# Two layers of attention and mixture of experts: the first layer's expert blocks and its attention steps, interleaved or one after the other

### Which function is being tuned?

```python
x = L0_attn_x                                            # (4, 256, 256) float32
xn = layernorm(x)                                        # no scale, no shift
x = x + attention0(xn) + moe0(xn)
xn = layernorm(x)
x = x + attention1(xn) + moe1(xn)
return x

def attention0(x):                                       # 32 query heads, 8 key heads, head size 8
    q, k, v = rope(x @ Wq), rope(x @ Wk), x @ Wv         # k, v repeated 4 times over the heads
    scores = where(causal, q @ k.T / sqrt(8), -max)
    return (softmax(scores) @ v) @ Wo

def moe0(x):                                             # t = x as 1024 rows of 256
    weights, indices = top_k(softmax(t @ gate_w.T), 2)   # 16 experts, inner size 176
    y = sum over experts e of swiglu(t, w1[e], w3[e], w2[e]) * w_e
    return y + swiglu(t, sw1, sw3, sw2)                  # shared expert, inner size 352

def attention1(x):                                       # 16 query heads, 8 key heads, head size 16
    q, k, v = x @ Wq.T + bq, x @ Wk.T + bk, x @ Wv.T + bv
    q, k = rotate(q), rotate(k)
    features(z) = [sin(p), cos(p)] / 4  with  p = (z / |z|) @ R.T
    kv = einsum('bhsf,bhsd->bsfd', features(k), v)       # a sum over the heads of one position
    out = einsum('bhsf,bsfd->bhsd', features(q), kv)
    return out.reshape(b, s, 256) @ Wo.T + bo

def moe1(x):                                             # 16 experts, inner size 128, top 2 by logits + bias
    scores = softmax(logits); the two chosen are scaled to sum 1
    return sum over experts of c_e * ((silu(x @ Wu[e]) * (x @ Wg[e])) @ Wd[e]) + shared expert (inner size 256)
```

### What was edited?

All 32 expert blocks of the first layer now run ahead of its attention steps, with four buffers for the rows in place of two; the maxima of the first four steps of batch 1 are taken inside blocks 20 to 26. The 32 attention steps follow, with the maxima 12 steps ahead in banks of their own. The causal mask of the weights is no longer two matmuls with `maskk` ahead of the exponent (those lines are gone from `scores`) but two `affine_select` on GpSimd behind it, and the copy of the current values moves from VectorE to GpSimd. Inside the steps of batch b + 1 run the gather, the output projection, the layernorm and the logits of batch b, and in those of batch b + 2 its q, k, v, rotation and angles. What the last batches leave, the router and the trigonometry come behind the loop. The loads of the stacked queries and keys, of the second layer's weights and the copies of rows (VectorE to ScalarE) are moved to fit, and a number of tiles share other memory than before.

```diff
-RING = (2, 4)
+RING = (4, 4)
+LEAD = 4
+EARLY = (20, 22, 24, 26)
+SIDE = 4
...
+        def greatest_bank(n):
+            return 4 if n < G0 + LEAD else 0
+
+        def nmT_bank(b):
+            return 3 if b else 7
+
...
-            sp.wait_ge(sh_h[0], 2 * len(SCH0))
-            sp.wait_ge(ones_ready, 2)
-            load_stack(sp, 1)
-
-            sp.wait_ge(sh_y, NT)
-            sp.wait_ge(ones_ready, 3)
-            load_stack(sp, 2)
-            for b in range(B):
-                batch_steps(sp, b, step0)
-                if b == 0:
-
-                    sp.wait_ge(main_done, G0 * 2)
-                    load_stack(sp, 3)
-            store(0, NBLK - 1, RING[0] - 1)
+            def stack_part(b, pk, keys_only=False, queries_only=False):
+
+                r = pk * PARTS * HD0
+                if not keys_only:
+                    sp.dma_start(qs[b][r:r + PARTS * HD0, :, :].rearrange("p h t -> p (h t)"),
+                                 q_dram[:, :, b, :, :].rearrange("a d h t -> (a d) (h t)")).then_inc(stack_in[b], 16)
+                if not queries_only:
+                    sp.dma_start(ks[b][r:r + PARTS * HD0, :, :].rearrange("p g t -> p (g t)"),
+                                 k_dram[pk, :, b, :, :].rearrange("d g t -> d (g t)").unsqueeze(0).broadcast_to([PARTS, HD0, G0 * S]))\
+                        .then_inc(stack_in[b], 16)
+
+            for j in range(NBLK):
+                reload(0, j, j % RING[0])
+                if j == 4:
+                    sp.wait_ge(sh_y, NT)
+                    sp.wait_ge(ones_ready, 3)
+                if j in (4, 7, 10):
+                    stack_part(1, (j - 4) // 3)
+                store(0, j, j % RING[0])
+
+
+            sp.wait_ge(blk_Y[0], NBLK)
+            for pk in range(PARTS):
+                stack_part(2, pk)
+            sp.dma_start(wqkv1, a["wqkv1"]).then_inc(wqkv1_in, 16)
+            for pk in range(PARTS):
+                stack_part(3, pk, queries_only=True)
+
+            sp.wait_ge(main_done, 2 * G0)
+            for pk in range(PARTS):
+                stack_part(3, pk, keys_only=True)
+            sp.dma_start(w_in[1], a["w_in1"]).then_inc(moe_w_in[1], 16)
+
+            sp.wait_ge(main_done, 2 * 2 * G0)
+            sp.dma_start(sh_in[1], a["sh_in1"]).then_inc(sh_w_in[1], 16)
+            sp.dma_start(sh_out[1], a["sh_out1"]).then_inc(sh_w_in[1], 16)
 
             sp.wait_ge(main_done, 2 * 3 * G0)
-            for dst, src in ((wqkv1, "wqkv1"), (sh_in[1], "sh_in1"), (sh_out[1], "sh_out1")):
-                sp.dma_start(dst, a[src]).then_inc(w1_in, 16)
-            sp.wait_ge(blk_Y[0], NBLK)
-
-            for i in range(NT):
-                sp.wait_ge(yg_in[i], 16 * TOP)
-            sp.dma_start(w_in[1], a["w_in1"]).then_inc(moe_w_in[1], 16)
             sp.dma_start(w_out[1], a["w_out1"]).then_inc(moe_w_in[1], 16)
...
+            def allowed(s, k):
+
+                for n, half in enumerate((0, TPB)):
+                    pool.wait_ge(exp_done, s * 2 + 1 + n)
+                    if s or n:
+                        pool.wait_ge(masked, s * 2 + n)
+                    w = pr[k][:, half * R0 * P:(half + 1) * R0 * P].rearrange("p (h q) -> p h q", h=R0)
+                    nc.gpsimd.affine_select(out=w, in_=w, pattern=[[0, R0], [1, P]], compare_op=ALU.is_ge, fill=0.0, base=0,
+                                            channel_multiplier=-1).then_inc(masked, 1)
+
+            def current(b, g):
+
+                s = b * G0 + g
+                if s == 1:
+                    pool.wait_ge(vcur_ready, 1)
+                if s >= 2:
+                    pool.wait_ge(pv_done, s - 1)
+                nc.gpsimd.tensor_copy(vcur[:, s % 2, :, 0:VROW], vext[:, b * TPB:(b + 1) * TPB, g, :]).then_inc(vcur_ready, 1)
+
+            def gather_part(n):
+
+                i, k = n // TOP, n % TOP
+                if n == 0:
+                    pool.wait_ge(blk_T[0], NBLK)
+                    for r in range(RING[0]):
+                        pool.wait_ge(y_stored[r], 16 * TURNS)
+                if i >= SIDE and k == 0:
+                    pool.wait_ge(combined[0], i - SIDE + 1)
+                gather(0, i, [k])
+
+            at = {s: n for n, s in enumerate([*range(2, 10), *range(15, 19), *range(23, 27)])}
+            for s in range(NBLK):
+                b, g = s // G0, s % G0
+                current(b, g)
+                allowed(s, s % 2)
+                if s in at:
+                    gather_part(at[s])
+                if b and g == 5:
+                    deviations(1, (b - 1) * TPB, b * TPB)
+            deviations(1, NT - TPB, NT)
...
-            def step0(b):
-                def body(s, g, k, turn):
-                    gated(0, s, I0)
-                    if opens(g, b):
-                        maxima(b)
-                    if later(s, 1):
-                        drawn(s - 1)
-                        result(0, *before(s, k, turn, RING[0]))
-                    weigh(s, k)
-                return body
-
             maxima(0)
-            for b in range(B):
-                batch_steps(act, b, step0(b))
-            drawn(NBLK - 1)
+
+            def rows(l, j):
+
+                act.wait_ge(blk_T[l], j + 1)
+                if l == 0 and j:
+
+                    act.wait_ge(blk_H[0], j)
+                activate(xgT[:], bank(0, D).rearrange("p (c t) -> p c t", c=DC), ACT.Copy).then_inc(blk_xT[l], 1)
+
+            rows(0, 0)
+            for j in range(NBLK):
+                gated(0, j, I0)
+                if j + 1 < NBLK:
+                    rows(0, j + 1)
+                if j:
+                    result(0, j - 1, (j - 1) % RING[0], (j - 1) // RING[0])
             result(0, NBLK - 1, RING[0] - 1, NBLK // RING[0] - 1)
...
+            for s in range(NBLK):
+                b, g = s // G0, s % G0
+                weigh(s, s % 2)
+                ahead(b, g, 0)
+                if s:
+                    drawn(s - 1)
+                ahead(b, g, 1)
+            i = NT - TPB
+            drawn(NBLK - 1)
+            shared(1, SCH1, [0])
+            squared(i - 2)
+            attn_out(B - 1)
+            turned_out(i - 2)
+            squared(i - 1)
+            angles_out(i - 2)
+            turned_out(i - 1)
+            angles_out(i - 1)
+            shared(1, SCH1, [1])
+            xT_pair(B - 1)
...
-            def step0(b):
-                def body(s, g, k, turn):
-                    if later(s, 1):
-                        hidden(s - 1)
-                    if follows(s, 1):
-                        rows(s + 1)
-                    gated(0, s, I0)
-                    if b + 1 < B:
-                        greatest(s + G0, g)
-                    if later(s, 1):
-                        normalise(s - 1)
-                    values(b, s, g, k)
-                return body
-
-            rows(0)
-            for b in range(B):
-                batch_steps(dve, b, step0(b))
-                if b + 1 < B:
-                    maxima(b + 1)
+
+            for j in range(NBLK):
+                if j:
+                    hidden(j - 1)
+                gated(0, j, I0)
+                if j in EARLY:
+                    greatest(G0 + EARLY.index(j), EARLY.index(j))
             hidden(NBLK - 1)
...
+            def ahead(b, g, point):
+
+                i, o = (b - 1) * TPB, (b - 2) * TPB
+                if b >= 2:
+                    if (g, point) == (0, 0):
+                        biased(o)
+                    if (g, point) == (0, 1):
+                        biased(o + 1)
+                        rotate(o)
+                    if (g, point) == (1, 0):
+                        rotate(o + 1)
+                if b >= 1:
+                    if (g, point) == (4, 0):
+                        add_pair(b - 1)
+                        combine(0, i)
+                    if (g, point) == (4, 1):
+                        combine(0, i + 1)
+                    if (g, point) == (5, 0):
+                        measured(b - 1)
+                    if (g, point) == (6, 1):
+                        normalised(1, [i])
+                        normalised(1, [i + 1])
+                    if (g, point) == (7, 1):
+                        logits_out(b - 1)
+
+            for s in range(NBLK):
+                b, g = s // G0, s % G0
+                n = s + G0 + LEAD
+                if s >= 2:
+                    normalise(s - 2)
+                if n < NBLK:
+                    greatest(n, n % G0)
+                    if n % G0 == G0 - 1:
+                        maxima(n // G0)
+                if s == 0:
+                    dve.wait_ge(w1_in, 112)
+                ahead(b, g, 0)
+                ahead(b, g, 1)
+            i = NT - TPB
+            normalise(NBLK - 2)
+            biased(i - 2)
+            biased(i - 1)
+            normalise(NBLK - 1)
+            shared(1, SCH1, [0])
+            rotate(i - 2)
+            add_pair(B - 1)
+            combine(0, i)
+            combine(0, i + 1)
```

(208 more changed lines are left out.)

349 lines of the change are left out of this document (168 added, 181 removed).

### What does the profiler show before the change?

One profiled execution on the slowest core, in us unless ns is written; L12 is line 12 of the kernel. 1 busy time (PEld: TensorE's weight loads), 2 busy tenths in 40 slices (PEclk: granted clock), 3 DMA queues, 4 the chain that ended last, 5 costly groups with the idle time before them and its releaser, 6 DMA issues.

```text
span 540.7 us, 8266 instructions
## 1 busy us (share of the span) xinstructions
PE 414.6 (77%) x2728; PEld 270.4 (50%) x2728; DVE 340.0 (63%) x817; ACT 179.0 (33%) x415; POOL 146.9 (27%) x149
## 2 busy tenths in 40 slices
PE   3977889128999299999999996588577666666794
PEld 2633457015666166666666655344343444444562
DVE  4567848304566055665563324785776899999935
ACT  2242420003444134444445552122134444444310
POOL 2237100100000000000000006700560677777674
PEclk9997899658999599999999999587699999999998
DMA  8973766650113401111111105391121233444264
GB/s 292 432 320 133 158 165 133 127 120 32 51 40 81 91 32 48 41 44 50 50 42 53 50 30 184 89 404 53 58 98 39 68 97 100 108 108 103 74 180 142
DMA packets 53827, 61.10 MB, mean 113 GB/s; under 512 B 21505, under 2 KB 49538, under 8 KB 53026
## 3 DMA queue, kind: packets, MB, share of 16 engines
q1 hardware_dynamic: 49577, 51.26, 32.0%
q0 software_dynamic: 3072, 8.39, 4.7%
q10 hardware_dynamic: 1136, 0.92, 0.6%
HBM read 39.51 MB, written 20.84 MB: 112 GB/s over the span
## 4 chain that ended last, share of the span: by engine, by line
PE 45%; DVE 16%; DMA 12%; POOL 11%; issue 9%; ACT 3%; SPq 3%; ACTq 1%; POOLq 0%; DVEq 0%
PE ps L1325 7%; PE ps L1340 6%; PE ps L1248 5%; POOL stack L546 5%; PE ps L1425 4%; DMA xg<-xg_scratch 4%; PE ps L1408 4%; PE ps L1274 4%; POOL big L573 3%; DMA k_parts<-xg 3%; PE ps L1407 3%; DVE xnb L1197 2%; DMA xnb<-nmT 2%; DVE dots L1191 2%; PE ps L1374 2%
## 5 line engine op out<-in xcount | busy, mean ns | idle before, releaser
L546 POOL DMA_INDIRECT stack<-yg_scratch,slot x32 | 31.0, 970 | 239.5 <-DMA yg_scratch<-yb 230.7
L1325 PE MATMUL ps<-wreg,xgT 128*128 x256 | 80.6, 439 | 0.6 <-ACT xgT L792 0.6
L945 DVE COPY xgT<-ps 128x256 f32<-128x256 f32 x32 | 13.6, 424 | 92.2 <-PE ps L1325 91.4
L1340 PE MATMUL ps<-wreg,hT 88*128 (+1 forms) x192 | 55.8, 400 | 2.0 <-ACT hT L787 0.5
L573 POOL TENSOR_TENSOR big<-wreg 128x384 f32<-128x384 f32 x32 | 41.2, 1290 | 37.6 <-DVE dots L1191 20.9
L1325 PEld LDWEIGHTS ps<-wreg,xgT 128*128 128x128 f32 x256 | 45.1, 196 | 10.2 <-issue 2.3
L539 POOL DMA_INDIRECT xg_scratch<-xnb,slot x32 | 33.5, 1047 | 49.4 <-DVE slot L901 40.2
L1332 PE MATMUL ps<-const,hh 128*88 128x128 f32 (+1 forms) x96 | 22.9, 294 | 27.7 <-DVE hh L956 27.2
L1318 PE MATMUL ps<-const,xg 128*128 128x128 f32 x128 | 25.5, 282 | 22.7 <-issue 17.9
L1274 PE MATMUL ps<-xnb,front 128*128 128x512 f32 (+1 forms) x80 | 38.0, 625 | 2.5 <-DVE wreg L933 2.5
L1010 DVE TENSOR_REDUCE nm<-ps 128x4 f32<-128x1024 f32 x32 | 38.9, 1217 | 0.4 <-PE ps L1381 0.4
(11 more groups left out here) (186 smaller groups left out, 819.9 us busy)
## 6 DMA issues: line engine op xcount, KB each, us to landing
xg<-xg_scratch SPq DMA_DIRECT2D x64, 128.0 KB, 2.2
yg_scratch<-yb SPq DMA_DIRECT2D x64, 128.0 KB, 1.7
wreg<-in_w_in SPq DMA_DIRECT2D x1, 5632.0 KB
xg_scratch<-yb SPq DMA_DIRECT2D x1, 4096.0 KB, 19.1
wreg<-in_w_in SPq DMA_DIRECT2D x1, 4096.0 KB, 12.4
wreg<-in_w_out SPq DMA_DIRECT2D x1, 2816.0 KB
stack<-q_parts SPq DMA_DIRECT2D x6, 384.0 KB
wreg<-in_w_out SPq DMA_DIRECT2D x1, 2048.0 KB, 16.9
```

Source lines behind the costliest of these rows:

```text
L546: nc.gpsimd.indirect_dma_start(out=results[:, i, k, :], out_offset=None, in_=yg_dram[l], in_offset=bass.IndirectOffsetOnAxis(ap=slot[l][:, ...
L1325: last = mm(bank(1, 2 * width), xgT[:, c, :], w_in[l][:, bass.ds(e, 1), c, :].rearrange("p e n -> p (e n)"), start=c == 0, stop=c == DC - 1)
L1340: last = mm(bank(3, D), hT[0:kp, k, :], w_out[l][:, bass.ds(e, 1), k, :].rearrange("p e n -> p (e n)"), start=k == 0, stop=k == kc - 1)
```

### How fast was the old version?

| | before |
|---|---|
| median of 3 runs | 539.55 us (537.44 to 547.94) |
| the profiled execution's own time | 542.45 us |
| its span in the profile | 540.7 us |
| mean granted TensorE clock | 0.917 |
| PE busy | 414.6 us, 77% |
| DVE busy | 340.0 us, 63% |
| ACT busy | 179.0 us, 33% |
| POOL busy | 146.9 us, 27% |
| chain that ended last, shares by engine | PE 45%, DVE 16%, DMA 12%, POOL 11%, issue 9% |

### What was predicted before the run?

Before: an empty start, 32 joint steps bound by TensorE, a serial front. After: blocks to 205 us, attention to 333, about 55 us serial, products near 388 instead of 419.76, rest unchanged: 506 us, between 490 and 525.

### Did it help?

Run time went down by 1.4%.

The changed kernel took 532.04 us (median of 4, 530.26 to 532.35) against 539.61 us (median of 4) before, a ratio of 0.986 with a 95% interval of 0.981 to 0.990: 1.4% faster, which by the mark of 2% isn't counted as faster, and about a quarter of the gain forecast. The profiled execution took 532.35 us, with a span of 530.6 us and a mean granted clock of 0.906. In a second measurement the ratio was 0.988 (0.982 to 0.994). The granted clock of the changed kernel varied more there than that of the one before: its ten executions had a median of 537.77 us, from 525.66 us at a mean granted clock of 0.926 to 547.74 us at 0.874, while the thirteen of the kernel before had clocks of 0.903 to 0.928 and a median of 542.40 us.

The account below looks back on a forecast made before the run.

Parts of the forecast that it names:

- The empty start: Wait of 22.65 us from 104.91 us behind a load of rows; blocks start near 105 us, removing some 22 us.
- Blocks of 3.0 us: First layer's 32 expert blocks, about 3.0 us each alone; with four early maxima 100 us, to 205 us.
- Attention steps of 4.0 us: The 32 attention steps after the blocks, front's work included: 4.0 us each, 128 us in all, to 333 us.
- The serial front of the second layer cut from 93.5 to about 55 us: First gather to first attention product: about 55 us stays serial, so products start near 388 us instead of 419.76.
- Taking the mask off TensorE: Attention steps lose two mask matmuls, about 0.4 us a step, leaving TensorE 2.9 us a step.
- The strongest way to the other side: GpSimd becomes the chain between exponent and values: step 5.5 us, kernel 553 us; slower by over 2% had chance 0.06.

### Why was the prediction wrong?

The forecast was 506 us, 32 to 35 us less than before; the kernel took 532.04 us, 7.6 us less. The direction was right and the size wrong by a factor of four. The front below is the serial part of the second layer ahead of its first attention product. Point by point:

- The empty start, forecast to give some 22 us: right. The four loads of rows go ahead of the stack loads, and the first up projection starts at 103.75 us in place of 128.3, 24.5 us earlier.
- Blocks of 3.0 us, ending near 205 us: a little long. The blocks ran 2.76 us each alone and were done at about 199 us.
- Attention steps of 4.0 us, 128 us in all: too small by 2 to 16 us. From the last block's down projection to the last values it's 137.3 us in one profile of the changed kernel, 130.3 us in another, and up to 143.5 us in three more whose edits lie behind this stage. The forecast saw GpSimd's masks as the danger; TensorE waited 3.7 us for them in total. It did not see two other things. The stacks of batch 2 now lie where the expert weights were, so they are loaded only after the last block, and TensorE stood 4.3 us for them in one profile and 8.5 us in the other. And the granted clock from 300 to 340 us was 0.83 in the first profile and 1.00 in the second, which reached the last values 6.1 us earlier though it had the longer wait. The blocks ended 6 us early and the steps took 9 us too long, so the last values came at 335.25 us where the forecast had 333: the two misses nearly cancelled, which is luck.
- The serial front of the second layer cut from 93.5 to about 55 us: **this is the step that failed.** It's 75 us in both profiles of the changed kernel, 20 us more, and that's nearly all of the miss: products start at 410.36 us, not at 388. The forecast took the 55 us from the pieces of the chain before without a breakdown, and had no term for what the new order makes the engines wait for. In the new order VectorE first multiplies the shared expert's last two units and only then reduces the angles. It waits 7.6 us for these units from TensorE and ScalarE, and the range reduction starts 9 us after VectorE is done with what it needs (396.56 and 387.6 us). With that product moved behind the range reduction, the front was 8.7 us shorter and the kernel took 525.3 us (ratio 0.965). With the last tile's q, k and v also computed ahead of the transposes of the tile before it, the stretch around them was 5.6 us shorter, 1.6 of it because they ran at the full clock, the front was 61.2 us and the kernel 520.21 us (ratio 0.955); that run also moved the first shared unit behind the last batch's output projection, and what this brought isn't separated. Filling TensorE's waits in the front with matmuls that nobody reads, and nothing else, made the front 4.2 us shorter: so much at least is the half clock. The order thus accounts for some 14 of the 20 us by two experiments and the clock for some 4 by a third. These may overlap, all together weren't tried, and at least 2 us stay open.

The main cause of the measured outcome is thus this: the change removes 24.5 us of empty start and 22.4 us of the serial front, and pays 37.6 us for it between them, because 32 block steps (95 us) and 32 attention steps with the front's work (137 us) take longer one after the other than the joint steps took (194 us), which kept TensorE busy and from 220 to 330 us at the full clock. In the attention steps the clock was 0.87 on average. The gain on the front would be about 36 us but for the waits that the new order of the in-order engines put into it; 3.3 us of that came back behind it, where the rows of the first expert block were then late.

One part of the forecast was priced right and still brought nothing that the time shows. Taking the mask off TensorE was put at 0.4 us a step. With the mask put back on TensorE an attention step without other work took 3.32 us in place of 2.88, but the kernel took 534.85 us (ratio 0.985), the same within the intervals. The granted clock was 1.00 from 240 to 340 us with it. With the masks on GpSimd TensorE has 2.71 us to wait for VectorE's rotation near 308 us, in place of 1.53 us, and in five of six profiles the clock fell to half right behind that wait. In the sixth it held, and the stage took 130.3 us against 138.4 us with the mask on TensorE: at the same clock the moved mask is worth 8 us. So the saving is real and is given back where the clock falls. That unloading TensorE is what makes it fall fits these profiles, but no run changed the waits alone, so it isn't shown. The Trainium skill's page "TensorE: Matmul & The Clock Gate", section "HAM oscillation — how this bites in real kernels", says that a kernel whose TensorE idles again and again between bursts can go back and forth between half and full rate. The traces here agree as to the swing: in one profile of the changed kernel the same 24 matmuls take 0.86 us at 301.75 us, 1.51 us at 308.99 us and 0.86 us again at 317.92 us.

The strongest way to the other side, a step of 5.5 us with GpSimd as the chain, didn't come about: its masks take 0.63 to 0.67 us each.

### What carries over to other kernels?

When serial work is moved beside other work, list what stays serial with its order on every in-order engine, and walk it once for each engine: a consumer placed one call too early, here the shared expert's product ahead of the range reduction, cost more than the whole measured gain. Price a change that unloads TensorE by the granted clock too: 0.44 us a step saved was worth 8 us of the kernel where the clock held and next to nothing where it fell. And a buffer that shares memory with weights can be filled only when the last user is done; look at how long its load takes to land before counting on it. When one wait is taken out, look for the path that comes next: here the scatter and load of the rows took 3.3 of 13.9 us back.

### What did the runs show of the hardware?

- The same program, unchanged, had spans of 530.6 and 523.9 us with TensorE's granted clock at 0.83 and 1.00 (of 2.4 GHz) in one stretch of 40 us. The times of its ten executions in the second measurement follow the mean granted clock, from 525.66 us at 0.926 to 547.74 us at 0.874.
- More matmuls, nearly the same time: with two matmuls more in each of 32 steps the clock held, and the attention stage was 138.4 us, against 136.8 us without them in a profile where the clock fell and 130.3 us in one where it held too.
- TensorE's clock fell to half right behind waits of 2.71 us (five profiles of six) and of 1.60 us (three of six), and didn't behind waits of 1.53 and 0.42 us at the same places of the kernel with more work on TensorE (one profile).
- The last piece of the keys, 96 KB, landed 16.25 us after its issue in one profile and 18.5 to 20.5 us in the six others, while a load of rows of 128 KB took 2.2 us. It's queued behind the other pieces, so how much is its own isn't separated. The Trainium skill's page "DMA: Bandwidth & Descriptors", section "Rules for kernel authors", says that a transfer whose outermost dimension is a zero-stride broadcast of c copies is confined to at most c engines; the load of the keys has such a dimension of 3. No run here changed its shape.
- An affine select of 128 x 512 float32 takes GpSimd 0.63 to 0.67 us in place, half of what its product of 128 x 384 takes (1.28 us).
